# Turning the order of query tiles round in every other pair of heads

## What was changed

`small_tile(u)` gives the small tile of unit u, counted over all pairs. Before, the first 8 units have tiles 7 to 0 and every later pair has 0 to 7. After, the even pairs (0, 2, 4, 6) have 7 to 0 and the odd pairs 0 to 7. The sizes of the steps, the places of blocks in the two ring buffers and the waits for them are worked out from this function when the program is built.

```diff
 def small_tile(u):
 
-    return UNITS - 1 - u if u < UNITS else u % UNITS
+    return u % UNITS if u // UNITS % 2 else UNITS - 1 - u % UNITS
```

## What the kernel has to compute

```python
scores = (einsum("bshc,btc->bsht", q_lat, kv_cache)
          + einsum("bshr,btr->bsht", q_pe, k_pe)) * SCALE      # 16 heads
scores = where(causal, scores, -1e30)
attn = softmax(scores)
out_lat = einsum("bsht,btc->bshc", attn, kv_cache)             # C = 64
out = einsum("bshc,hdc->bshd", out_lat, wkv_b[:, NOPE:]).reshape(B, S, H * VD) @ wo.T
x = x + layernorm(out)
x = x + layernorm(down(silu(gate(layernorm(x))) * up(layernorm(x))))
```

## The kernel as it stood

| | |
|---|---|
| median of three runs | 1051.47 us (1051.33 to 1053.66) |
| profiled execution | 1048.37 us, span 1046.5 us, clock 0.984 |
| PE busy | 976.8 us, 93% |
| DVE busy | 876.4 us, 84% |
| ACT busy | 804.6 us, 77% |
| POOL busy | 585.4 us, 56% |
| share of the chain that ended last | PE 62%, DVE 23%, POOL 6% |

### One profiled run, no edit

How to read it: one execution, slowest core, us unless ns; L and a number is a source line. 1 busy time by engine, 2 the same in 40 slices (tenths; PEclk the granted TensorE clock), 3 DMA queues, 4 the chain that set the end, 5 groups by cost and what they waited for, 6 DMA issues and landing times.

```text
span 1046.5 us, 28067 instructions
## 1 busy us (share of the span) xinstructions
PE 976.8 (93%) x10846; PEld 841.7 (80%) x10846; DVE 876.4 (84%) x1647; ACT 804.6 (77%) x1246; POOL 585.4 (56%) x974
## 2 busy tenths in 40 slices
PE   3779999999999999999999999999999977999997
PEld 2579878898889888988988898889888855787775
DVE  4489989998999899989998998999899976656674
ACT  3479889999999889989989999999999954333321
POOL 3546655566556556655565566566556764456522
PEclk9789999999999999999999999999999989999998
DMA  5059989999999999989989998999899972000100
GB/s 124 1 113 218 191 154 187 197 196 178 191 203 180 189 189 200 192 179 204 194 175 184 197 206 170 201 201 176 182 174 203 197 174 72 1 23 19 40 21 20
DMA packets 594193, 159.98 MB, mean 153 GB/s; under 512 B 580880, under 2 KB 593808, under 8 KB 594064
## 3 DMA queue, kind: packets, MB, share of 16 engines
q1 hardware_dynamic: 594064, 158.23, 79.2%
HBM read 13.47 MB, written 2.10 MB: 15 GB/s over the span
## 4 chain that ended last, share of the span: by engine, by line
PE 62%; DVE 23%; POOL 6%; issue 3%; DMA 3%; ACT 2%; SPq 1%; POOLq 0%; DVEq 0%; ACTq 0%
PE scores L734 9%; PE scores L736 8%; PE scores L735 8%; DVE prob L1371 7%; DVE scores L1363 6%; PE latent L760 5%; PE latent L762 4%; PE latent L761 4%; PE shared L641 4%; PE scores L641 3%; PE shared L642 3%; PE shared L643 3%; PE scores L642 2%; PE scores L643 2%; DVE negmax L1366 2%
## 5 line engine op out<-in xcount | busy, mean ns | idle before, releaser
L1371 DVE TENSOR_TENSOR prob<-prob 128x640 f16<-128x640 f32 (+7 forms) x384 | 375.9, 979 | 0.7 <-ACT prob L1002 0.7
L1065 ACT ACTIVATE prob<-scores,negmax 128x640 f32<-128x640 f32 (+7 forms) x384 | 330.7, 861 | 25.2 <-DVE negmax L1366 14.2
L1002 ACT ACTIVATE prob<-prob 128x640 f16<-128x640 f32 (+7 forms) x384 | 310.3, 808 | 26.9 <-DMA probT<-prob 1.5
L734 PE MATMUL scores<-kT_hi,q_hi 128*128 128x512 f32 (+2 forms) x688 | 272.3, 396 | 0.1
L1363 DVE CUSTOM_DVE_ANT_0 scores<-scores,mask 128x640 f32<-128x640 f32 (+7 forms) x256 | 219.6, 858 | 48.0 <-PE scores L736 47.8
L760 PE MATMUL latent<-v_hi,probT 128*128 128x65 f16 x2176 | 243.1, 197 | 5.5 <-ACT raw_out L1002 3.4
L760 PEld LDWEIGHTS latent<-v_hi,probT 128*128 128x128 f16 x2176 | 196.6, 97 | 55.1 <-issue 31.8
L736 PE MATMUL scores<-kT_hi,q_lo 128*128 128x512 f32 (+2 forms) x688 | 240.3, 349 | 0.0
L761 PE MATMUL latent<-v_lo,probT 128*128 128x64 f16 x2176 | 239.6, 192 | 0.0
L735 PE MATMUL scores<-kT_lo,q_hi 128*128 128x512 f32 (+2 forms) x688 | 239.1, 348 | 0.0
L762 PE MATMUL latent<-v_hi,probT 128*128 128x65 f16 x2176 | 238.2, 193 | 0.0
(11 more groups left out here) (193 smaller groups left out, 1813.2 us busy)
## 6 DMA issues: line engine op xcount, KB each, us to landing
probT<-prob SPq DMA_TRANSPOSE x384, 3.7
out_T<-L_attn_x SPq DMA_DIRECT2D x4, 512.0 KB, 5.3
wqn<-L_attn_wq SPq DMA_DIRECT2D x8, 256.0 KB, 3.8
wo_sb<-L_attn_wo SPq DMA_DIRECT2D x16, 128.0 KB, 2.7
x_res<-L_attn_x SPq DMA_DIRECT2D x4, 512.0 KB, 4.0
out<-result SPq DMA_DIRECT2D x8, 256.0 KB, 2.1
wqr<-L_attn_wq SPq DMA_DIRECT2D x16, 64.0 KB, 2.9
w_int<-L_ffn_wq_down SPq DMA_DIRECT2D x2, 352.0 KB, 4.1
```

The costliest lines, as they stand in the source:

```text
L734: pe.matmul(dst, qh, kh, start=True, stop=False)
L1002: return act.activation(dst, src, ACT.Copy, **kw)
L1065: act.activation(prob[:, g % PROB_SLOTS, 0:w], scores[:, g % SCORE_SLOTS, st["first"]:st["first"] + w], ACT.Exp, bias=negmax[:, r, part:pa ...
L1371: dve.tensor_tensor(split_of(g, 1), prob[:, g % PROB_SLOTS, 0:w], split_of(g, 0), ALU.subtract)\
```

## Timing with the edit

The edit cost 0.64% of the run time.

| | before | after |
|---|---|---|
| median | 1052.12 us (1051.33 to 1053.66, 4 runs) | 1058.93 us (1058.2 to 1060.0, 4 runs) |
| ratio | | 1.0064, 95% interval 1.0046 to 1.0081 |
| profiled execution | 1048.37 us, span 1046.5 us | 1058.25 us, span 1056.5 us |
| PE busy | 976.8 us | 979.2 us |
| DVE busy | 876.4 us | 878.7 us |

The kernel is 6.8 us slower, outside the predicted range. No engine has more work. The two profiled executions lie 9.9 us apart, more than the medians, since the one of before is among the fastest of its kernel. Three windows (length, then the busy time of each engine, the granted clock and the DMA share) say in which stage the time went: first the kernel before, up to the end of pair 0, to the end of attention, to the end.

What follows compares the result with a forecast made beforehand. TensorE was taken to bound attention. Three turned pairs, each 0.5 us above 99.0 us, add 1.5 us and the joins nothing; the forecast was 1052.6 us, with 1048.9 to 1056.5 us as the range.

Steps and rivals of the forecast that it cites:

- What limits the kernel: Attention stage: TensorE sets the pace, its matmuls busy 97.15 to 97.57 us of a pair's 99.0 us.
- a ceiling of 1.4 to 1.9 us per pair: TensorE's idle time per pair in attention, claimed as the most a new order of units can win.
- a turned pair takes 87.0 us plus its first unit: Pairs 2, 4 and 6: units 2 to 8 take 87.0 us as in pair 0; 99.5 us with the first.
- The other term: First, middle unit of a turned pair: put at 12.5 us, like the last unit of pair 1.
- The sum of the two: Turned pair: 87.0 plus 12.5 us is 99.5 us, 0.5 us above 99.0; three pairs give 1.5 us.
- The joins: Six changed joins between pairs: an outer-to-outer join costs the next pair nothing, as pair 1 takes 99.0 us.
- The way to the other side: Turned pairs: first unit in 11.5 us, TensorE's idle time filled, 3 x 1.9 us back, about 1045.8 us; faster side 0.17.

## Looking back

### Why the prediction was wrong

**The main cause.** The kernel came out 6.8 us slower (1058.93 against 1052.12 us; ratio 1.0064, 1.0046 to 1.0081), where 1.1 us more than the 1051.47 us known then had been forecast, with 1056.5 us as the upper bound. A turned pair (one that runs from the middle unit outwards) starts with fast units, 23.25 us for twelve steps where a forward pair has 25.5 us. In just these steps SyncE has to issue, besides the twelve transposes of the probabilities, the eight weight loads for the pair and the next. It took 26.3 us for this in pair 4, without a pause, and fell behind: a step's transpose was issued up to 5.5 us after its probabilities were ready, in the mean of the second unit 4.0 us where it had been 2.3 us. So the transposes land late, and TensorE waits for them in front of the value matmuls: 7.1 us in all where it was 2.0 us. With every pair but the last turned the kernel took 1065.50 us; with the loads moved 20 steps later in the same order it took 1055.13 us, that wait fell from 10.1 to 1.4 us, and the time from ready to issue from 4.3 to 0.4 us. In the old order the later loads brought no gain (1052.34 us, ratio 1.0023). That the loads at a turned pair's start are the main cause is shown by these runs; that they act through SyncE's queue is read from the traces.

**What limits the kernel: right, but not enough.** That TensorE sets the pace of attention, busy for 97 to 98 of 99 us, holds after the change too (97.4 to 98.0 us in every pair from 1 to 6). From it the prediction took a ceiling of 1.4 to 1.9 us per pair for what could be won. It gives none for what can be lost: idle time that the old order did not have.

**The step that failed: "a turned pair takes 87.0 us plus its first unit", taken from pair 0.** Pair 0 runs in the turned order, but it does not have the load of a later pair. SyncE's queue at its start, in the kernel before:

```profile
59.29 0.57 SPq L307 DMA_DIRECT2D wqn<-L_attn_wq  x1
65.26 1.64 SPq L344 DMA_TRANSPOSE probT<-prob  x1
66.95 0.59 SPq L309 DMA_DIRECT2D wqr<-L_attn_wq  x1
```

The largest load, 256 KB, went out at 59.29 us into a pause of 5.4 us in which no transpose was issued, and SyncE stood idle for 6.5 us in pair 0's first twelve steps; in pair 4 of the turned kernel a transpose follows that load within a microsecond (463.11 and 463.78 us), and 1.6 us of small gaps are all that is left. And the first steps of pair 0 have no values of an earlier pair to add. Units 2 to 8, 87.0 us in pair 0, took 88.25 us in pair 2, 90.75 us in pair 4 (561.00 - 470.25) and 89.75 us in pair 6 (761.75 - 672.00). The three turned pairs were forecast to cost 1.5 us; by the windows they cost 99.75 + 102.25 + 101.25 less 99.0 + 99.25 + 99.25, which is 5.75 us, and 6.5 us by the starts of VectorE's once-per-unit instruction, which the windows round to a quarter of a microsecond. Another 1.3 us went in forward pairs 3 and 5, which were put at nothing. The other term, the first unit at 12.5 us, was off the other way: it took 11.5 us in pair 2.

**The sum of the two without the collision was right by luck.** With the loads of the turned pairs moved, pairs 2, 4 and 6 each took 99.5 us, the figure of the forecast, but by two errors that cancel: 11.5 us for the first unit and 88.0 us for the other seven, against 12.5 and 87.0 in the forecast. (The sum was not carried through either: 1051.47 + 1.5 is 1053.0 us, and 1052.6 us was forecast. The 0.4 us do not matter beside the miss.)

**The joins: not the main cause, not shown to be free.** That an outer-to-outer join costs the next pair nothing was read from pair 1 (99.0 us). The forward pairs 3 and 5 behind such joins took 100.0 and 99.5 us where they had taken 99.0. Their first units are as before (12.3 us); the time is in the third unit, 13.0 and 12.45 us in place of 12.3, behind a wait for transposes of 1.1 us in each. There too SyncE was further behind in the second unit (4.2 and 3.1 us, against 2.3 before). With the loads moved in the turned pairs only, forward pairs 3 and 5 lost 1.0 and 3.2 us in the same way, and pair 1, behind the same kind of join, nothing. So the join may well leave SyncE late at the start of the next pair; that was not tested by itself. But with all pairs but the last turned there is no more than the one outer-to-outer join of the old kernel and no middle-to-middle join, and the loss doubled to 13.7 us.

**The way to the other side did not come about.** The prediction's strongest rival had a middle unit start in 11.5 us and fill TensorE's idle time, for 1045.8 us in all. The middle unit is as fast as that, but being faster it asks for transposes faster, and the idle time grew.

**What the small loads show, and the page on it.** With the number of transfers issued kept, and nearly all the bytes of the loads left out (one partition's row each), the kernel with all pairs but the last turned fell from 1065.50 to 1056.49 us; the old order with the same small loads took 1051.10 us, no measurable gain (ratio 0.9988, 0.9967 to 1.0009). But SyncE also needed less time to issue small loads, 3.7 us for a pair's eight in place of 4.6 us, so the 9.0 us cannot be put down to the bytes alone. The Trainium skill, page "DMA: Bandwidth & Descriptors", section "Issuing engines are not separate DMA queues", says that all DMAs end on the same 16 engines and interleave, and that issuing from several engines saves only sequencer time, usually small beside the transfer. Here that time was not small: a transpose took SyncE 1.44 us to issue in the median and 3.8 us from issue to landing, and the delay arose before the issue. Whether the loads would do no harm when another engine issues them wasn't tried.

**What stays open.** With small loads the turned order is still 5.4 us slower than the old one with small loads (1056.49 and 1051.10 us), 0.9 us for each of six pairs, and ScalarE still waits 5.0 us for transposes there. How that splits between the issuing of eight small loads, outer units that meet the side work at the pair's end (with all pairs turned and later loads the last unit of pair 1 took from 245.5 to 260.75 us, 15.25 us, where pair 0's outermost took 14.5; the next pair's first unit is shorter for it, 10.75 us) and the reuse of buffers was not taken apart. Nor was it how the gain of the small loads splits between their bytes and their shorter issuing. It was not measured either how often late transposes strike: in a single execution pair 2 escaped with 99.75 us while pair 4 lost 3 us, and a forward pair lost 3.25 us once (102.25 us) with its loads at the old place. Part of that may hang on something else in the traces: about every 10 us, in the kernel before as well, there is a microsecond in which packets take far longer than elsewhere (478 to 479 us in the kernel after: a DMA share of 2.13 at 34 GB/s, against 1.24 to 1.28 at some 285 GB/s in a full one). Each of the four waits above 1 us in the kernel after begins within 3 us behind one. What these stops are, and what they add, is not shown.

### What to carry to other kernels

An order of units that leaves every count and every engine's work alone can still move bursts of background transfers onto the units that leave the queue which issues them least slack. Before turning an order round, list what is tied to the place in the loop (here weight loads at steps 0 to 7) and see what it will now stand beside; and look at how long the issuing queue is busy there, not only at bytes. The first pass of a loop is a poor stand-in for later ones: look at what its transfers meet before its time is carried over. And where the order is wanted, move the loads along with it: that took 10.4 us of a 13.7 us loss back.

### What had not been expected of the hardware

The time from issue to landing of the transposes does not tell of the trouble. Its median is 3.7 us before, 3.8 us after and 3.7 us with all pairs but the last turned, though TensorE's wait for them went from 2.0 to 7.1 and 10.1 us. Nor does its longest: 6.1, 6.3 and 6.7 us, but 6.6 us with the loads moved too, where the wait was 1.4 us. What differs is the time before the issue, from the end of VectorE's instruction to the start of SyncE's: in the second unit of a pair 2.3 us before, 4.0 us in turned pairs, and 0.4 us with six turned pairs and moved loads.

A microsecond in which the DMA engines are full, at 283 to 291 GB/s, reads as a share of 1.24 to 1.28, not 1.00. Such a stretch, in the third unit of pair 1 with all pairs but the last turned (windows of 1 us, the last two columns are the DMA share and GB/s):

```profile
186.00:187.00 1.00, 0.66 (x17) 0.66 (x17) 1.00 (x2) 1.00 (x2) 0.20 (x1) 1.00 1.27 286
187.00:188.00 1.00, 1.00 (x7) 0.87 (x7) 1.00 (x2) 0.91 (x3) 0.00 (x0) 1.00 1.24 283
188.00:189.00 1.00, 1.00 (x10) 1.00 (x10) 1.00 (x2) 0.85 (x2) 0.00 (x0) 1.00 1.20 254
```

The mean over a pair of the kernel before is a share of 1.03 at 190 GB/s. By the share that is some 80% of a full microsecond (1.03 / 1.27), by the bytes two thirds (190 / 286); the mean share also holds the microseconds above 2 in which few bytes flow.
